# Gates r and z summed in turn on the bank that holds h times U3, and the loop over groups written out

### What is the reference?

```python
h = x
for _ in range(T):                                   # T = 3
    a_in = jnp.einsum('nm,bmd->bnd', in_mat, h)      # in_mat and out_mat are both adj
    a_out = jnp.einsum('nm,bmd->bnd', out_mat, h)
    av = jnp.concatenate([a_in, a_out], axis=-1)
    z = jax.nn.sigmoid(_lin(av, w3_w, w3_b) + _lin(h, u3_w, u3_b))
    r = jax.nn.sigmoid(_lin(av, w4_w, w4_b) + _lin(h, u3_w, u3_b))
    hv = jnp.tanh(_lin(av, w5_w, w5_b) + _lin(r * h, u5_w, u5_b))
    h = (1.0 - z) * h + z * hv
```

### What was edited?

The products r and z are both added up on top of h times U3 in GQ. The weights of z become W3 - W4 (`W34`, subtracted once on VectorE at the start), so that the bank, which holds hU3 + aW4 for r, holds hU3 + aW3 after z's product is added. ScalarE's tanh reads GQ itself; the copy to `hu` and VectorE's two sums are gone. z's product waits for r's tanh; `v5` waits for `a_lo` instead of r's sum. The loop of passes 1 to 11 is written out like the others. The order strings of all engines are new; of the gates on TensorE and ScalarE:

```diff
-    g_hu.0+1 m_v.0+2 m_v.1+2 m_q.0+2 m_q.1+2 c_out0.0+3 g_hu.1+1 g_r.0+1 m_score.0+2 c_out0.1+3
-    m_score.1+2 g_r.1+1 g_z.0+1 m_score.2+2 g_v.0+1 g_z.1+1 m_score.3+2 c_x1t.0+3 c_x1t.1+3 g_v.1+1
+    g_hu.0+1 m_v.0+2 m_v.1+2 m_q.0+2 m_q.1+2 g_r.0+1 g_hu.1+1 m_score.0+2 g_r.1+1 m_score.1+2 m_score.2+2
+    g_v.1+1 m_score.3+2 g_v.0+1 g_z.0+1 m_turn.0+2 c_x1t.0+3 c_x1t.1+3 g_u5.0+1 m_turn.1+2 g_u5.1+1
...
-            with iterate(1, NG - most) as g:
-                iteration(g)
-            for g in range(NG - most, NG):
+            for g in range(1, NG):
                 iteration(g)
...
             def r_tanh_part(g, n):
                 k_ = n % KB
-                act.wait_ge(r_sum, step(g, n) + 1)
-                act.activation(rt[:, k_, :, :], rt[:, k_, :, :], ACT.Tanh, bias=bias_r[:, k_:k_ + 1], scale=0.5).then_inc(r_tanh, 1)
+                act.wait_ge(r_mm, step(g, n) + 1)
+                act.activation(rt[:, k_, :, :], feat(GQ)[:, k_, :, :], ACT.Tanh, bias=bias_r[:, k_:k_ + 1], scale=0.5).then_inc(r_tanh, 1)
...
+                dve.tensor_tensor(raw_3[0], raw_3[0], raw_4[0], ALU.subtract).then_inc(raw_ready, 1)
+                dve.wait_ge(raw_ready, 5)
...
-            def r_sum_part(g, n):
-                k_ = n % KB
-                dve.wait_ge(r_mm, step(g, n) + 1)
-                dve.wait_ge(hu_copied, step(g, n) + 1)
-                dve.tensor_tensor(rt[:, k_, :, :], feat(GP)[:, k_, :, :], hu[:, k_, :, :], ALU.add).then_inc(r_sum, 1)
...
-                features(GQ, o, U3, hhi, hlo).then_inc(hu_mm, 1)
+                features(GQ, o, U3, hhi, hlo, stop=False).then_inc(hu_mm, 1)
 
             def r(g, n):
...
-                features(GP, o, W4, ahi, alo).then_inc(r_mm, 1)
+                features(GQ, o, W4, ahi, alo, start=False).then_inc(r_mm, 1)
 
             def z(g, n):
                 o = n % KB
-                pe.wait_ge(hu_copied, step(g, n) + 1)
                 pe.wait_ge(a_lo, step(g, n - o) + KB)
-                features(GQ, o, W3, ahi, alo).then_inc(z_mm, 1)
+                pe.wait_ge(r_tanh, step(g, n) + 1)
+                features(GQ, o, W34, ahi, alo, start=False, again=True).then_inc(z_mm, 1)
 
             def v5(g, n):
-                pe.wait_ge(r_sum, step(g, n) + 1)
+                pe.wait_ge(a_lo, step(g, n - n % KB) + KB)
                 features(GP, n % KB, W5, ahi, alo, stop=False)
```

More of the change, by code:

```diff
@@ L40 @@
 TENSOR_ORDER = """
-    c_y.0+3 m_x3t+1 g_a.0+1 g_a.1+1 m_x2t.0+2 m_x2t.1+2 c_y.1+3 g_turn.4+0 g_turn.5+0 m_k.0+2 m_k.1+2
-    g_hu.0+1 m_v.0+2 m_v.1+2 m_q.0+2 m_q.1+2 c_out0.0+3 g_hu.1+1 g_r.0+1 m_score.0+2 c_out0.1+3
-    m_score.1+2 g_r.1+1 g_z.0+1 m_score.2+2 g_v.0+1 g_z.1+1 m_score.3+2 c_x1t.0+3 c_x1t.1+3 g_v.1+1
-    g_u5.0+1 g_u5.1+1 m_turn.0+2 m_turn.1+2 c_h.0+3 c_h.1+3 g_turn.0+1 m_mix.0+2 c_h.2+3 g_a.2+1
-    g_turn.1+1 m_score.4+2 c_h.3+3 m_score.5+2 g_hu.2+1 g_a.3+1 m_turn.2+2 c_s2+3 g_hu.3+1 m_turn.3+2
@@ L46 @@
[L46 to L49, removed]
+    g_u5.5+0 m_x3t+1 g_a.0+1 g_a.1+1 g_turn.4+0 m_x2t.0+2 m_x2t.1+2 g_turn.5+0 c_out0.1+3 m_k.0+2 m_k.1+2
+    g_hu.0+1 m_v.0+2 m_v.1+2 m_q.0+2 m_q.1+2 g_r.0+1 g_hu.1+1 m_score.0+2 g_r.1+1 m_score.1+2 m_score.2+2
@@ new lines @@
+    g_v.1+1 m_score.3+2 g_v.0+1 g_z.0+1 m_turn.0+2 c_x1t.0+3 c_x1t.1+3 g_u5.0+1 m_turn.1+2 g_u5.1+1
+    m_mix.0+2 c_h.0+3 g_z.1+1 c_h.1+3 c_h.2+3 m_score.4+2 g_turn.0+1 c_h.3+3 m_score.5+2 g_turn.1+1 g_a.2+1
+    m_turn.2+2 c_s2+3 g_a.3+1 m_turn.3+2 g_hu.2+1 m_mix.1+2 g_hu.3+1 m_score.6+2 m_score.7+2 g_r.2+1 c_et+3
+    g_r.3+1 c_hp.0+3 m_turn.4+2 g_v.2+1 c_hp.1+3 m_turn.5+2 g_v.3+1 m_mix.2+2 g_z.2+1 g_u5.2+1 g_u5.3+1
+    m_turn.6+2 m_turn.7+2 g_z.3+1 g_turn.2+1 m_mix.3+2 c_y.0+4 g_a.4+1 m_proj.0+2 g_turn.3+1 m_proj.1+2
@@ L50 @@
+    g_a.5+1 g_hu.4+1 g_hu.5+1 c_y.1+4 g_r.4+1 g_r.5+1 g_z.4+1 g_v.4+1 c_out0.0+4 g_z.5+1 g_v.5+1 g_u5.4+1
 """
 SCALAR_ORDER = """
[L52 to L60, removed]
@@ L61 @@
-    c_norm1.1+3 g_rhi.5+1 g_ztanh.4+1 g_vtanh.4+1 g_vtanh.5+1 g_ztanh.5+1 m_ht+2 m_h0hi+2 m_x2hi.0+3
-    m_x2hi.1+3 g_ahi.0+2 m_khi.0+3 m_khi.1+3 g_ahi.1+2 g_hucopy.0+2 m_vcopy.0+3
+    m_ptcopy.5+1 m_exp.7+1 m_ohi.2+1 g_ztanh.2+0 g_vtanh.2+0 m_ptcopy.6+1 g_vtanh.3+0 m_ptcopy.7+1
+    g_ztanh.3+0 g_hncopy.2+0 c_eluexp.1+2 m_ohi.3+1 g_hhi.2+0 g_hhi.3+0 g_hncopy.3+0 c_yhi.0+3 g_ahi.4+0
+    g_ahi.5+0 m_norm0.0+1 g_rtanh.4+0 m_norm0.1+1 c_yhi.1+3 g_rtanh.5+0 g_rhi.4+0 g_ztanh.4+0 c_norm1.0+2
+    g_rhi.5+0 g_ztanh.5+0 g_vtanh.4+0 c_norm1.1+2 g_vtanh.5+0 m_ht+1 m_h0hi+1 m_x2hi.0+2 m_x2hi.1+2
@@ new lines @@
+    m_khi.0+2 g_ahi.0+1 g_ahi.1+1 m_khi.1+2 m_vcopy.0+2 m_vcopy.1+2 m_qhi.0+2 m_qhi.1+2 g_rtanh.0+1 g_norm+0
+    c_norm0.0+3 g_rtanh.1+1 m_exp.0+2 g_rhi.0+1 g_rhi.1+1 m_exp.1+2 c_norm0.1+3 g_ztanh.0+1 m_ptcopy.0+2
+    c_x1hi.0+3 c_x1hi.1+3 g_vtanh.0+1 m_ptcopy.1+2 m_exp.2+2 c_hcopy.0+3 m_ohi.0+2 g_vtanh.1+1 g_ztanh.1+1
+    c_hcopy.1+3 m_exp.3+2 g_hncopy.0+1 c_hcopy.2+3 g_hhi.0+1 g_hhi.1+1 c_hcopy.3+3 g_hncopy.1+1 m_exp.4+2
+    m_ptcopy.2+2 m_ptcopy.3+2 g_ahi.2+1 g_ahi.3+1 m_ohi.1+2 c_exp+3 m_exp.5+2 c_etcopy+3 g_rtanh.2+1
@@ L63 @@
+    m_exp.6+2 g_rtanh.3+1 m_ptcopy.4+2 g_rhi.2+1 g_rhi.3+1 c_eluexp.0+3
 """
 VECTOR_ORDER = """
[L65 to L73, removed]
@@ L74 @@
-    g_zsum.5+1 m_norm1.0+2 m_norm1.1+2 g_update.4+1 g_update.5+1 m_x2lo.0+3 m_x2lo.1+3 m_h0lo+2 g_res+1
-    m_klo.0+3 m_klo.1+3 g_alo.0+2 g_alo.1+2
+    m_prd.2+2 m_max.4+2 m_prd.3+2 g_hlo.0+1 m_max.5+2 g_hlo.1+1 c_scores+3 m_olo.1+2 g_alo.2+1 g_alo.3+1
+    c_erd+3 m_prd.4+2 m_max.6+2 m_max.7+2 g_rh.2+1 m_prd.5+2 c_eluin.0+3 g_rh.3+1 g_rlo.2+1 g_rlo.3+1
+    m_prd.6+2 c_eluin.1+3 c_eluout.0+3 m_prd.7+2 m_olo.2+2 c_stats.2+3 g_update.2+1 g_update.3+1 m_olo.3+2
+    c_eluout.1+3 g_hlo.2+1 m_obias.0+2 g_hlo.3+1 m_stats.0+2 m_obias.1+2 g_alo.4+1 m_stats.1+2 c_stats.3+3
@@ new lines @@
+    g_alo.5+1 c_ylo.0+4 g_rh.4+1 m_x3sum.0+2 c_ylo.1+4 m_stats.2+2 g_rh.5+1 m_x3sum.1+2 g_rlo.4+1
+    m_stats.3+2 g_rlo.5+1 m_norm1.0+2 m_norm1.1+2 g_update.4+1 g_update.5+1 m_x2lo.0+3 m_x2lo.1+3 m_h0lo+2
+    g_res+1 g_alo.0+2 m_klo.0+3 m_klo.1+3 g_alo.1+2 g_stats+1 c_x1sum.0+4 c_stats.0+4 m_qlo.0+3 m_qlo.1+3
+    g_rh.0+2 c_x1sum.1+4 m_max.0+3 c_stats.1+4 g_rh.1+2 m_max.1+3 m_prd.0+3 g_rlo.0+2 g_rlo.1+2 m_max.2+3
+    m_prd.1+3 m_max.3+3 c_x1lo.0+4 c_x1lo.1+4 g_update.0+2 m_olo.0+3 g_update.1+2
@@ L76 @@
 """
 POOL_ORDER = """
-    c_xb+3 g_rstd+0 m_x2b+2 m_keep+1 c_rstd.0+3 c_rstd.1+3 m_pnorm.0+2 m_pnorm.1+2 m_pnorm.2+2 m_pnorm.3+2
-    c_enorm+3 m_pnorm.4+2 m_pnorm.5+2 m_pnorm.6+2 m_pnorm.7+2 c_rstd.2+3 m_residual.0+2 m_rstd.0+2
-    m_residual.1+2 m_gamma.0+2 m_rstd.1+2 c_rstd.3+3 m_gamma.1+2 m_rstd.2+2 m_rstd.3+2
+    m_rstd.2+1 m_rstd.3+1 m_keep+1 c_xb+3 m_x2b+2 g_rstd+0 c_rstd.0+3 c_rstd.1+3 m_pnorm.0+2 m_pnorm.1+2
+    m_pnorm.2+2 m_pnorm.3+2 c_enorm+3 m_pnorm.4+2 m_pnorm.5+2 m_pnorm.6+2 m_pnorm.7+2 c_rstd.2+3
@@ L81 @@
+    m_residual.0+2 m_rstd.0+2 m_residual.1+2 m_rstd.1+2 m_gamma.0+2 c_rstd.3+3 m_gamma.1+2
 """
-SYNC_ORDER = "c_load+4 m_spread.0+2 g_store+0 m_spread.1+2"
+SYNC_ORDER = "m_spread.1+2 c_load+4 g_store+0 m_spread.0+3"
 AHEAD = 4
@@ L103, in gnn_stack @@
         W0, WQ, WK, WV, WP = (pair(n, [128, KB, D]) for n in ("w0", "wq", "wk", "wv", "wp"))
-        W3, W4, W5, U3, U5 = (pair(n, [128, KB, D]) for n in ("w3", "w4", "w5", "u3", "u5"))
+        W34, W4, W5, U3, U5 = (pair(n, [128, KB, D]) for n in ("w34", "w4", "w5", "u3", "u5"))
         W1 = pair("w1", [128, KB, D + 2])
@@ L153, in gnn_stack @@
         ahi, alo = pair("a", [128, KB, G, N])
-        hu = sb("hu", [128, KB, G, N])
         rt = sb("rt", [128, KB, G, N])
@@ L220, in gnn_stack @@
         a_mm, a_hi, a_lo = sem("a_mm"), sem("a_hi"), sem("a_lo")
-        hu_mm, hu_copied = sem("hu_mm"), sem("hu_copied")
-        r_mm, r_sum, r_tanh, rh_done, rh_hi, rh_lo = (sem(n) for n in ("r_mm", "r_sum", "r_tanh", "rh_done", "rh_hi", "rh_lo"))
-        z_mm, z_sum, z_tanh = sem("z_mm"), sem("z_sum"), sem("z_tanh")
+        hu_mm = sem("hu_mm")
+        r_mm, r_tanh, rh_done, rh_hi, rh_lo = (sem(n) for n in ("r_mm", "r_tanh", "rh_done", "rh_hi", "rh_lo"))
+        z_mm, z_tanh = sem("z_mm"), sem("z_tanh")
         hv_mm, hv_tanh, hv_diff, hv_scaled, h_new = (sem(n) for n in ("hv_mm", "hv_tanh", "hv_diff", "hv_scaled", "h_new"))
@@ L254, in inner, with three @@
             return KB * (T - 1) * g + n
[L256 to L260, removed]
+        def three(pe, dst, lhs, rhs, start, stop, again=False):
+            pe.matmul(dst, lhs[0], rhs[1], start=start, stop=False, skip_group_check=again)
+            pe.matmul(dst, lhs[1], rhs[0], start=False, stop=False, skip_group_check=again)
+            return pe.matmul(dst, lhs[0], rhs[0], start=False, stop=stop, skip_group_check=again)
         def run(order, parts, iterate, prepare={}):
@@ L298, in gnn_stack @@
         raw_3 = [raw(PT[1], 0), raw(PT[1], 1)]
-        raw_4 = [raw(hu, 0), raw(hu, 1)]
+        raw_4 = [raw(hn, 0), raw(hn, 1)]
         raw_5 = [raw(rt, 0), raw(rt, 1)]
@@ L304, in gnn_stack @@
```

(29 more changed lines are left out.)

### What did one profiled run look like?

How to read it: one execution, slowest core, us unless ns; L and a number is a source line. 1 busy time by engine, 2 the same in 40 slices (tenths; PEclk the granted TensorE clock), 3 DMA queues, 4 the chain that set the end, 5 groups by cost and what they waited for, 6 DMA issues and landing times.

```text
span 1581.0 us, 28631 instructions
## 1 busy us (share of the span) xinstructions
PE 1438.1 (91%) x8768; PEld 1191.4 (75%) x8768; DVE 1300.8 (82%) x3824; ACT 1047.0 (66%) x2716; POOL 600.8 (38%) x843
## 2 busy tenths in 40 slices
PE   4757999999999999999999999999989999999985
PEld 3546788787777877777877787787778777877764
DVE  4555888989888898988889888898988889897765
ACT  3354858677585866758586675867668586867653
POOL 2243244535334452432435244343623434352400
PEclk8788999999999999999999999999999999999998
DMA  4101011020101102010110201001020110101000
GB/s 143 41 1 27 15 27 28 1 55 1 43 11 27 27 0 54 0 40 13 27 27 0 54 0 41 13 20 34 0 54 0 27 27 1 41 1 41 1 14 14
DMA packets 41257, 39.23 MB, mean 25 GB/s; under 512 B 3776, under 2 KB 41152, under 8 KB 41152
## 3 DMA queue, kind: packets, MB, share of 16 engines
q1 hardware_dynamic: 41152, 38.16, 9.3%
HBM read 12.98 MB, written 8.39 MB: 14 GB/s over the span
## 4 chain that ended last, share of the span: by engine, by line
PE 41%; DVE 32%; issue 13%; ACT 11%; POOL 1%; DVEq 0%; DMA 0%; ACTq 0%; SPq 0%; POOLq 0%
PE MP L258 4%; DVE r_lo L876 4%; PE MP L260 4%; PE MP L259 4%; DVE x L842 3%; PE GP L258 3%; PE GP L959 3%; ACT p L545 3%; PE GP L260 3%; PE GP L259 3%; DVE p L803 3%; PE GQ L258 3%; PE GQ L259 2%; PE GQ L260 2%; DVE rt L870 2%
## 5 line engine op out<-in xcount | busy, mean ns | idle before, releaser
L440 POOL TENSOR_TENSOR p<-p,prd 128x512 f32<-128x512 f32 x128 | 163.5, 1292 | 307.2 <-DVE prd L813 307.2
L545 ACT ACTIVATE p<-p,pnm 128x128 f32<-128x128 f32 x512 | 199.2, 395 | 33.2 <-DVE pnm L807 32.8
L258 PE MATMUL GP<-a_lo,w_hi 128*128 128x512 f32 x384 | 156.3, 407 | 0.0
L260 PE MATMUL GP<-a_hi,w_hi 128*128 128x512 f32 x384 | 151.9, 396 | 0.0
L259 PE MATMUL GP<-a_hi,w_lo 128*128 128x512 f32 x384 | 151.8, 395 | 0.0
L803 DVE CUSTOM_DVE_ANT_0 p<-MP,mask 128x128 f32<-128x128 f32 x512 | 117.8, 285 | 15.6 <-issue 15.6
L389 POOL TENSOR_TENSOR gln_ve<-gln_mv,eps 128x4 f32<-128x4 f32 x16 | 3.2, 203 | 330.9 <-DVE gln_mv L714 330.9
L545 ACT ACTIVATION_READ_ACCUMULATOR p<-p,pnm 128x1 f32 x512 | 98.5, 192 | 0.0
L605 ACT ACTIVATE zt<-zt,bias_z 128x512 f32<-128x512 f32 x96 | 68.9, 717 | 43.6 <-DVE zt L881 43.2
L258 PE MATMUL CP<-w_lo,c_hi 128*128 128x256 f32 (+1 forms) x256 | 77.9, 304 | 19.3 <-DVE c_lo L733 17.8
L860 DVE TENSOR_TENSOR rt<-GP,hu 128x512 f32<-128x512 f32 x96 | 66.3, 690 | 35.3 <-PE GP L260 33.6
(11 more groups left out here) (198 smaller groups left out, 4895.8 us busy)
## 6 DMA issues: line engine op xcount, KB each, us to landing
kd_both<-k_both SPq DMA_DIRECT2D x128, 128.0 KB, 2.6
xin<-in_x SPq DMA_DIRECT2D x16, 512.0 KB, 3.5
out<-hv SPq DMA_DIRECT2D x16, 512.0 KB, 2.9
p<-in_w SPq DMA_DIRECT2D x2, 256.0 KB, 4.6
p<-in_wqkv SPq DMA_DIRECT2D x2, 256.0 KB, 5.5
pt<-in_w SPq DMA_DIRECT2D x2, 256.0 KB, 3.3
hu<-in_w SPq DMA_DIRECT2D x2, 256.0 KB, 4.4
rt<-in_w SPq DMA_DIRECT2D x2, 256.0 KB, 4.9
```

What stands on the lines that cost most here:

```text
L258: pe.matmul(dst, lhs[0], rhs[1], start=start, stop=False)
L260: return pe.matmul(dst, lhs[0], rhs[0], start=False, stop=stop)
L440: pool.tensor_tensor(p, p, prd[b % 2][:, block_heads(k_)].unsqueeze(2).to_broadcast((128, HB, N)), ALU.mult).then_inc(sc_norm, 1)
L545: last = act.activation(p[:, h_, :], p[:, h_, :], ACT.Exp, bias=pnm[b % 2][:, h_:h_ + 1], scale=SCALE, accum_out=pden[b % 2][:, h_:h_ + 1])
```

### How long did it take before?

| | |
|---|---|
| time, median of 3 (lowest to highest) | 1582.06 us (1580.98 to 1585.13) |
| profiled execution: time, span | 1580.98 us, 1581.0 us |
| PE busy | 1438.1 us (91%), 8768 matmuls |
| DVE busy | 1300.8 us (82%) |
| ACT busy | 1047.0 us (66%) |
| POOL busy | 600.8 us (38%) |
| chain that ended last | PE 41%, DVE 32%, issue 13%, ACT 11% |

### What did the forecast say?

The prediction took TensorE to bound the loop, with VectorE close behind. Eleven passes giving 60 us and fill and drain some 15 us made 1582 - 75 = about 1507 us, range 1468 to 1545.

### Did it help?

Change in run time: -3.4%.

The kernel after took 1531.07 us (median of four executions, 1527.04 to 1534.37) against 1583.6 us; the ratio is 0.9656, 95% interval 0.9626 to 0.9685: 52.5 us less. The profiled execution took 1534.37 us, its span is 1532.5 us. VectorE's busy time fell from 1300.8 to 1118.5 us, ScalarE's from 1047.0 to 982.0 us, TensorE's from 1438.1 to 1425.3 us.

The account below looks back on a forecast made before the run.

Parts of the forecast that it names:

- A pass falls from 93 to about 87.5 us, eleven passes give 60 us: Main loop, four graphs a pass: TensorE gives back idle and stretched matmuls, 93 to about 87.5 us, 60 us over eleven passes.
- the 1 us a pass for matmuls stretched by late operands: TensorE in each pass: matmuls lengthened by operands arriving late give back some 1 us, besides 4.6 us of idle.
- Writing the loop out takes away the turn, 4.6 us a pass.: Loop's turn: VectorE idles 4.6 us there before c_lo, released only by issue; writing the loop out removes this each pass.
- VectorE gains nearly 13 us a pass, TensorE can give back only its 4.6 us of idle and some 1 us.: Each pass: VectorE is relieved of nearly 13 us, but TensorE's gain is limited to 4.6 us idle and some 1 us.
- z's wait for r's tanh is mostly hidden.: Gates: z's matmuls wait until r's tanh, 0.71 us, has read the bank; score, v or a turn between mostly hides it.
- Fill and drain give some 15 us.: Start and end of the kernel: each gate loses one VectorE step from its chain, giving some 15 us.
- The strongest way to the other side: Rival: 96 z's stall about 1 us each, written-out issue costs like turns, about 1600 us; slower by over 0.3%: chance 0.05.

### Why was the prediction right in direction and range, and which step failed?

The prediction was 1507 us, range 1468 to 1545; the change took 1531.1 us. The main cause of the gain is the new gates and the new orders of the engines together; on top of the written-out loop neither gains by itself. All with the loop written out and without a wait for the store, the time was 1556.5 us with old gates in old orders, 1562.3 us with the new gates alone, 1562.3 us with the new orders alone, and 1482.2 us with both. The change itself came to 1531.1 us because its new order of SyncE put the store of a finished group behind other DMAs; moving the store ahead gave 49 us more. That the prediction came within 24 us is in part luck: it missed this loss of 49 us, and it gave 75 us for a gain that is some 100 us without the loss.

- **"A pass falls from 93 to about 87.5 us, eleven passes give 60 us": the step that failed.** This is the mis-sized term. A pass came to 90.4 us on average. Over twelve passes, from the second transposing of x3 on TensorE to the fourteenth, the trace gave back 28.6 us (1113.5 to 1084.9), half of the term. What ate the rest was not foreseen at all: ScalarE's tanh of hv (the gated unit's new value) waited 52.1 us in 14 places for the store of the previous group, TensorE 39.0 us behind it, and in or after eight of these gaps TensorE ran at its lower clock for a while (mean granted clock 0.98 instead of 1.00). With the store issued first a pass took 86.3 us, below the 87.5 of the prediction. The diff showed the move in SyncE's order; the prediction priced no wait by it. Of the prediction's sum, the 1 us a pass for matmuls stretched by late operands came from no row; by the windows the busy time of 548 matmuls fell from 88.3 us before to 86.3 with the store first, 2 us.
- **"Writing the loop out takes away the turn, 4.6 us a pass."** Alone, in the old orders, it gave 27.4 us, the pass falling from 93.3 to 90.2 us: 3.1 of the 4.6. The new gates alone, with the loop kept, gave 15.5 us, and both together 21.6 us, less than the loop alone. They do not add up because either edit removes the same waits of TensorE on VectorE, 17.8 us for c_lo (the low part that the first layers' products read) and 11.0 us for r_lo (the low part of r times h). In the new orders, store first, keeping the loop cost 3 us in all, as the pause itself was gone: VectorE's first instruction came 0.3 us behind the loop's branch, where before it took 2.8 to 3.1 us and the first operation another 3. From 350 to 1150 us the kernel before fetched 44 packets of instructions on one queue, this loop 2. The Trainium skill, "Runtime: NRT & Kernel Launch", section "Instruction fetch mechanics", says that a taken branch to code outside what has been fetched forces a fetch before execution goes on; these traces agree, the pause standing where the fetches stand. Why one loop fetches and another does not is open: with the gates alone, 296 instructions of VectorE a pass went with 46 packets, in the new orders 298 with 2.
- **"VectorE gains nearly 13 us a pass, TensorE can give back only its 4.6 us of idle and some 1 us."** That TensorE is the limit held: with the store first it was busy 930.00 of 930 us. That relief of VectorE is enough did not: in the old orders the gates gave nothing on top of the written-out loop. The chain there runs through the layer norm behind the attention, over GpSimd, ScalarE and VectorE, with 2.5 us of gate operations that the change keeps and none that it removes; TensorE waits 1.2 us a pass at its end, of 2.7 us idle. That it holds the pass at 90 us is read from the chain, not shown by a run. The prediction took the orders as given and priced them at nothing.
- **"z's wait for r's tanh is mostly hidden."** Right: no wait of TensorE for r's tanh shows in the kernel after; in the old orders it was 7.7 us in 29 places.
- **"Fill and drain give some 15 us."** Near: 11.5 us ahead of the first of those twelve passes and 8.4 us behind the last, 19.9 us.
- **The strongest way to the other side,** late tanhs of r at 96 z's and written-out code as dear as the turns, did not come about: neither wait shows. Its price of about 1600 us was too low by its own terms: 96 stalls of 1 us on top of 1507 already give 1603, without the half of the gain that was to go as well.

What in the new orders does the work isn't settled. One part was isolated: keeping GpSimd's sum of x and b0 away from VectorE's norm of x3; with that sum put back beside the norm the kernel took 1491.4 instead of 1482.2 us. Whether the gates' old form, placed otherwise in the new orders, would lose less than 80 us wasn't tried.

### What carries over to other kernels?

When a change comes with new orders, read every engine's order for entries that wait on others and ask what stands behind them: here a store behind two unrelated DMAs held ScalarE, and through it TensorE, and undid half of the gain. Parts of a change need not add up: two edits can remove the same wait, and with the loop written out, taking work off VectorE gave nothing until the orders were laid out anew. A price seen in a trace, such as the pause at a loop's turn, belongs to that program: it fell from 4.6 us to 2.3 to 2.6 with fewer sums and was gone in other orders, so it is read again after each part of a change.

### What did the runs show of the hardware that wasn't expected?

A GpSimd operation can hold VectorE up for its whole length. With nothing changed in the operation, VectorE's norm of x3 took 895 ns before, 410 ns after, and 858 ns once GpSimd's sum of x and b0 was moved back beside it. With the sum there, the last two norm operations of a pass took 2.80 us while GpSimd's 2.41 us ran (timelines of VectorE and of GpSimd):

```profile
899.79 0.73 DVE L832 TENSOR_SCALAR x<-on,mln_rs,mln_mr 128x256 f32<-128x256 f32 x2
901.38 2.80 DVE L832 TENSOR_SCALAR x<-on,mln_rs,mln_mr 128x256 f32<-128x256 f32 x2 [0.86 <-POOL mln_mr L388]
```

```profile
901.30 2.41 POOL L415 TENSOR_TENSOR x<-xin,b_s 128x1024 f32<-128x1024 f32 x1
```

VectorE began 0.08 us after GpSimd and ended 0.47 us after it: by these rows it got almost nothing done meanwhile. The Trainium skill, "SBUF — State Buffer", section "SBUF: two separate sides", says that GpSimd shares a pair of ports with VectorE's operations in a mode that uses two ports, or with two inputs from SBUF beside a GpSimd operation that reads SBUF, and that whichever starts first holds the pair for its whole instruction while the other is blocked; these rows agree, GpSimd's sum having started first. The products of r and h show the same: before, 46 of the 96 ran beside a GpSimd operation on 128x512 elements and took 1223 ns on average, and 36 ran beside none and took 683 ns. After the change 2 of the 96 run beside one, and the 96 take 686 ns on average. VectorE's busy time fell by 182 us, of which the two sums account for 130; 30 came off the norm of x3 and 23 off these products. GpSimd's 128 products with 1/sum took 1051 instead of 1292 ns each; what held them before wasn't isolated.

The price of a loop's turn differs by engine: in the kernel before, the first instruction behind the branch came 2.8 to 3.1 us later on VectorE, and 0.2 to 0.3 us later on ScalarE and GpSimd.

TensorE's clock fell to 1.2 GHz for 3 to 7 us in or after gaps of 2.4 to 3.8 us in eight of twelve passes, and not after four others of 2.4 to 2.7 us; what decides between them isn't shown.
